# Moving the exponentials of the decays on ACT from the end of the q/k stage into the v stage

**Profiler page.** One profiled execution on the slowest core, in us unless ns is written; L12 is line 12 of the kernel. 1 busy time (PEld: TensorE's weight loads), 2 busy tenths in 40 slices (PEclk: granted clock), 3 DMA queues, 4 the chain that ended last, 5 costly groups with the idle time before them and its releaser, 6 DMA issues.

```text
span 2805.0 us, 78124 instructions
## 1 busy us (share of the span) xinstructions
PE 2492.1 (89%) x29120; PEld 2111.1 (75%) x29120; DVE 2013.1 (72%) x3590; ACT 1391.4 (50%) x2402; POOL 1829.5 (65%) x1773
## 2 busy tenths in 40 slices
PE   4639999998999999999998999999989896989998
PEld 4528787777777777778787878787878785878887
DVE  2777878787878787878787788878878786742321
ACT  3734645555555555554646464646464642432322
POOL 2477778686868686868686868685968683422322
PEclk9769999999999999999999999999999998999999
DMA  3411101111020202020202020202020202000000
GB/s 104 124 40 36 44 34 38 39 33 44 23 53 21 56 4 73 2 74 0 76 0 76 0 76 0 76 0 76 0 76 0 73 0 85 0 8 8 15 15 15
DMA packets 242325, 106.35 MB, mean 38 GB/s; under 512 B 218032, under 2 KB 231088, under 8 KB 237744
## 3 DMA queue, kind: packets, MB, share of 16 engines
q1 hardware_dynamic: 174560, 88.30, 11.1%
q10 hardware_dynamic: 67584, 17.05, 2.7%
q0 software_dynamic: 144, 0.52, 0.1%
HBM read 65.74 MB, written 40.11 MB: 38 GB/s over the span
## 4 chain that ended last, share of the span: by engine, by line
POOL 37%; issue 25%; PE 22%; DVE 6%; DMA 5%; ACT 3%; POOLq 1%; ACTq 1%; SPq 0%; DVEq 0%
POOL step_tmp L203 10%; POOL solve L205 10%; POOL inv_norm L420 5%; PE psA L614 4%; PE psB L614 4%; PE psT L614 3%; PE psW L716 3%; DMA solve<-prods_d 2%; POOL mixbuf L593 2%; PE psO L614 2%; POOL solve L456 2%; POOL solve L450 2%; POOL solve L444 2%; DVE conv L1104 2%; DMA prods_d<-rows 1%
## 5 line engine op out<-in xcount | busy, mean ns | idle before, releaser
L1104 DVE SCALAR_TENSOR_TENSOR conv<-psA,taps_v,conv 128x496 f32<-128x496 f32 (+2 forms) x768 | 550.2, 716 | 165.2 <-ACT conv L954 142.1
L1139 DVE SCALAR_TENSOR_TENSOR acc<-psW,rstd,acc 128x256 f32 (+1 forms) x1024 | 424.6, 477 | 110.2 <-POOL rstd L517 103.8
L205 POOL TENSOR_TENSOR solve<-solve,step_tmp 128x120 f32<-128x120 f32 (+20 forms) x496 | 434.2, 875 | 38.9
L969 ACT ACTIVATE y_halves<-qkT 128x512 fp32r<-128x512 f32 x256 | 161.9, 632 | 578.9 <-DVE qkT L1129 578.9
L517 POOL TENSOR_TENSOR rstd<-ms,half 128x4 f32<-128x4 f32 x256 | 274.4, 1072 | 251.2 <-DVE ms L1133 251.2
L203 POOL TENSOR_TENSOR step_tmp<-solve 128x120 f32<-128x120 f32 (+20 forms) x496 | 401.5, 810 | 26.0
L716 PE MATMUL psW<-wo_hi,y_halves 128*128 128x256 f32 x2048 | 402.8, 294 | 0.0
L700 PEld LDWEIGHTS psO<-mixbuf,vtok 128*128 128x128 f32 x2048 | 266.0, 191 | 89.7 <-DMA mixbuf<-mix_d 48.7
L700 PE MATMUL psO<-mixbuf,vtok 128*128 (+1 forms) x2048 | 271.7, 276 | 60.8 <-DMA mixbuf<-mix_d 47.8
L716 PEld LDWEIGHTS psW<-wo_hi,y_halves 128*128 128x128 f32 x2048 | 313.1, 189 | 3.9
L716 PE MATMUL psW<-wo_lo,y_halves 128*128 128x256 f32 x1024 | 289.1, 282 | 0.0
(11 more groups left out here) (240 smaller groups left out, 6000.9 us busy)
## 6 DMA issues: line engine op xcount, KB each, us to landing
prods_d<-rows ACTq DMA_DIRECT2D x128, 130.0 KB
solve<-prods_d SPq DMA_DIRECT2D x16, 1040.0 KB, 4.9
mix_d<-solve SPq DMA_DIRECT2D x16, 1024.0 KB, 4.1
mixbuf<-mix_d SPq DMA_DIRECT2D x128, 128.0 KB
wvz_in<-in_w_vz SPq DMA_DIRECT2D x16, 516.0 KB, 5.3
wqk_in<-in_w_qk SPq DMA_DIRECT2D x16, 260.0 KB, 4.6
solve<-in_x SPq DMA_DIRECT2D x8, 512.0 KB, 3.7
wo_in<-in_w_o SPq DMA_DIRECT2D x16, 256.0 KB, 5.4
```

The lines of the kernel that those rows point to most:

```text
L205: lambda: eng.tensor_tensor(rows_, rows_, tmp, ALU.subtract))
L969: act.activation(y_hi[k], yT, ACT.Copy).then_inc(y_high, 1)
L1104: return dve.scalar_tensor_tensor(d, s, w[:, TAPS - 1 - j:TAPS - j], d, ALU.mult, ALU.add)
L1139: last = dve.scalar_tensor_tensor(a, psWv[:, q, :], rstd[:, par, q:q + 1], a, ALU.mult, ALU.add)
```

**Starting point.**

| | before |
|---|---|
| time, median of 3 | 2809.45 us (2807.39 to 2813.38) |
| the profiled execution's own time | 2806.76 us |
| its span | 2805.0 us |
| TensorE matmul busy | 2492.1 us (89%) |
| VectorE busy | 2013.1 us (72%) |
| GpSimd busy | 1829.5 us (65%) |
| ACT busy | 1391.4 us (50%) |
| mean granted TensorE clock | 0.965 |

**Reference program.**

```python
beta = jax.nn.sigmoid(b_raw)
g = -jnp.exp(A_log) * jax.nn.softplus(a_raw + dt_bias)
decay = jnp.exp(g)
def step(state, inp):
    q_t, k_t, v_t, b_t, d_t = inp
    state = state * d_t[..., None, None]
    Sk = jnp.einsum('bhi,bhij->bhj', k_t, state)
    delta = (v_t - Sk) * b_t[..., None]
    state = state + jnp.einsum('bhi,bhj->bhij', k_t, delta)
    o = jnp.einsum('bhi,bhij->bhj', q_t, state)
    return (state, o)
```

**Change tried.** The call of `decay_exp` at the end of ACT's q/k stage, for the head after the coming v stage, is taken out. It is called in ACT's v stage instead, between its second and its third slot, for the same head. Both places are executed for 15 of the 16 heads; the very first call, `decay_exp(0)`, stays where it is. The table loads are not written in the kernel; they come with the change of function between silu and exp.

```diff
                 rows_out(w0 + (NCH - 1), 1, False)
-                if v_head is not None:
-                    decay_exp(v_head + 1)
-
             def tap_v(u, v):
...
                 slot(u0, 0, False)
                 slot(u0 + 1, 1, False)
+                if not (isinstance(i, int) and i == NKH - 1):
+                    decay_exp(i + 1)
                 with act.Fori(1, NCH - 1) as c:
                     for k in range(2):
                         slot(u0 + c * 2 + k, k, False)
```

**Predicted.** TensorE was taken to bound the v stage: 2.65 - 0.35 - 0.3 = 2.0 us a head, 30 us over 15, plus 18 us for the clock, sums to 48 us, 2857 us; 8 in 10 between 2830 and 2880.

**Outcome.** The edit cost 3.7% of the run time.

| | before | after |
|---|---|---|
| time, median | 2808.46 us | 2913.17 us (2911.46 to 2915.57, 4 runs) |
| ratio to before | | 1.037 (95% interval 1.0352 to 1.0388) |
| span of the profiled execution | 2805.0 us | 2910.8 us |
| ACT busy | 1391.4 us | 1480.4 us |
| ACT instructions with a span | 2402 | 2477 |

The kernel is 105 us slower. ACT executes 75 instructions more, though the diff adds none. The groups of ACT's instructions by line show which; the columns are count, then busy us, mean ns of one, and idle time before them with what ended it.

The account below looks back on a forecast made before the run.

Parts of the forecast that it names:

- nothing is added and nothing removed: ACT: the change only moves, 15 times, two table loads and two exponentials, 4.15 us in all.
- The displaced block: Behind the v stage's second slot: the moved 4.15 us of ACT work is exposed and delays the next silu to vtok.
- the wait: TensorE, mix matmuls behind the moved block: waits 2.65 us for vtok in each of 15 heads.
- the clock: TensorE after the 2.65 us wait: a low-clock stretch loses 1.2 us, 18 us over 15 heads, thought likelier than not.
- The gain of 0.35 us a head at the old place: First slot: without the block ACT's tap, the DVE convolution and next projection come only about 0.35 us earlier.
- GpSimd's slack: Slack in the GpSimd and DVE chain takes back about 0.3 us a head.
- The rival, that idle ACT time absorbs the block: v-stage slots: no new TensorE wait, each head starts 0.35 us or more earlier; about 2803 us, faster given 0.06.

Follow-up runs that it names:

- second pair of kernels: Kernel before plus a one-element exponential behind the v stage's second slot, 2893.58 us; the same plus a one-element silu behind it, 2857.88 us.
- A block of about 3 us at the same place: Kernel before plus one exponential and one silu of one element each behind the v stage's second slot, no loop loads: 2857.88 us, ratio 1.0174.

**Why the prediction was wrong.**

The measured time is 2913.17 us, 105 us over before; the forecast was 2857 us, slower by 48 us. The direction was right. One step put the time out of the range, and two terms of the sum were mis-sized against each other.

**The step that failed: "nothing is added and nothing removed".** The prediction moved a block of two table loads and two exponentials, 15 times, and counted 4.15 us each. In the kernel the moved exponentials stand directly ahead of the loop over the middle slots. The loop can then be entered with the table of exp and is re-entered with the table of silu, and the kernel as built loads silu's table in every pass: 90 loads ahead of the silu to `vtok` instead of 15. This is about half of the outcome. With a silu of one element put between the exponentials and the loop, the loop had no load and the kernel took 2861.06 us, so the 75 extra loads cost 52 us; in a second pair of kernels, which kept the exponentials at their old place, they cost 36 us (2893.58 against 2857.88 us). In the loop's own slots the price was the same in both pairs, 3.2 us a head or about 47 us; the second pair got 11 us of it back because TensorE waited less for the first silu of the v stage (18.8 against 30.2 us in all). The kernel does not write its loads, so their place had to be asked for again once a change of function stood at the entry of a loop; the prediction did not ask.

The Trainium skill, "ScalarE activation tables: per-element evaluation and per-set limits", section "Table sets in the compiler and the runtime", says that the back end places table loads per block. The counts agree with it, if the body of the loop is such a block: it holds a load of silu's table for each pass where an exponential stands ahead of the loop (90 in all), and none where a silu does. The same page gives a load as 1283 ns, and the 90 loads of the trace have a mean of 1283 ns.

**The displaced block: the wait was right, the clock was under-sized.** The prediction had TensorE wait 2.65 us for `vtok` behind the block, a half-speed stretch behind that, and a small gain where the block had stood, 48 us in all with 18 us for the clock. The trace has a wait of 2.66 us, then 2 us at a granted clock of 0.50 (1.2 GHz) and 2 us at 0.74. With the loads taken out of the loop, the change cost 52.5 us. In that kernel the waits for `vtok` are 39.9 us, as forecast (15 times 2.65). The mean granted clock fell from 0.965 to 0.954, an estimated 33 us over its span of 2862.3 us beside 2805.0 us before, and not 18 us.

A block of about 3 us at the same place shows what the clock does near the block and what it does elsewhere. The wait was 1.35 us, the clock stayed at 1.00, and the second and third slots took 13.8 us instead of 16.7 us, 2.9 us less for a wait that is only 1.3 us shorter. Yet that kernel took 2857.88 us, only 3 us less. It kept the exponentials where they were, and there TensorE's waits for the first silu of the v stage rose from 12.8 to 30.2 us, each of about 2.1 us and with a first slot at a clock of 0.76. So the low clock that the shorter block spared in one place came at another.

**The gain of 0.35 us a head at the old place: gross larger, net absent.** The prediction looked at ACT's tap there and missed that TensorE's first mix matmuls of a head waited for the silu behind the block: 12.8 us in 11 waits, 0.9 us a head and not 0.35. With the block moved these waits are gone. But with the exponentials of 15 heads left out, and only a copy of one element in their stead, the kernel took 2809.17 us against 2808.54 us. The waits were gone there too, while the mean granted clock was 0.959 instead of 0.965, an estimated 17 us, and the first slots took 6.8 to 7.1 us, where before most took 5.6 us. That the lower clock took the gain back follows from these sizes; why the clock fell is not shown.

**GpSimd's slack: about as said for the block, more for the loads.** The prediction let the GpSimd chain take back 0.3 us a head. The pair of slots behind the block went from 12.62 to 12.24 us once the block was ahead of it, 0.4 us; VectorE's wait of 1.05 us for GpSimd in it is gone. The loads in the loop met a larger one: four pairs of slots grew by 0.95 us each, but the third pair, which took 13.87 us without loads, with VectorE waiting for GpSimd, took 13.29 us with them. So five loads made 3.2 us a head and not 4.7.

**The rival, that idle ACT time absorbs the block, did not happen.** ACT does idle in a slot, but it idles waiting for its inputs. Work put between the end of a slot and the next silu to `vtok` delays TensorE's next matmuls by all but about 1.5 us of itself: the block of 4.15 us made them wait 2.66 us, one of 2.96 us made them wait 1.35 us.

The main cause of the outcome, then, is two things of about equal weight: the block of 4.15 us now stands on the chain from ACT to TensorE's mix matmuls (52.5 us), after having cost nothing on balance where it was, and it stands ahead of a loop, which puts a load of 1.28 us into each pass (52 us). With the loads taken out of the loop, the forecast of 2857 us would have missed by 4 us (2861.06 us). Part of that nearness is luck: the clock was under-sized by about 15 us, and the waits that went away at the old place by about 8 us the other way.

**What to carry to other kernels.**

An activation of another table ahead of a loop costs one load for each pass of the loop, not one: count the loads by line in the built kernel, and put one small activation of the loop's function ahead of the loop. An engine that is 50% busy can have its cheapest place where it already does its extra work; look for what it waits for on either side of a place, not for its share. When a stall of a few us is added to TensorE, a stall of that length in the same trace prices the clock right behind it, but not the whole: low-clock stretches can come or go at another stage, so give the clock a wide range.

**What the runs showed of the hardware.**

- A wait of 1.35 us left TensorE's granted clock at 1.00; one of 2.66 us was followed by 2 us at 0.50. The block behind these was only 1.2 us longer (4.15 us and 2.96 us), but second and third slot took 2.9 us more.
- Low-clock stretches move with small shifts of timing. The same first slot, same work, took 5.6 us at 1.00 or 7.1 us at 0.76 in different heads of one execution: 7.1 us in the four of 12 heads in which TensorE had waited 2.12 to 2.15 us at its start, and 5.6 to 5.8 us in the eight with a wait of 0.59 us or less. With two table loads and two one-element activations added behind the second slot, at the other end of the stage, the wait was 2.1 us and the slot took 7.0 us in all heads looked at. Changes worth tenths of a microsecond a head, such as the 0.35 us here, can't be read from TensorE's chain alone.
- Two one-element activations with their two loads took 2.96 us of ACT (1.28 us a load, 0.20 us an activation). The Trainium skill, "ScalarE: Activation LUTs", section "What ACT_TABLE_LOAD costs", counts 1283 ns for the load and 1380 ns for a drain, 2.66 us for a switch. In these timelines the next activation starts 1.3 us behind the start of the load, at 1131.01 behind 1129.71, so the trace agrees with the load and shows no drain; the measurement decides.
